# Broadcast B rows in a ring of two groups, with five product tiles and six result tiles

### Which function is being tuned?

```python
def step(h, t):
    delta_t, B_t, x_t, C_t = t
    dA = jnp.exp(delta_t[..., None] * A)          # A: 256 channels x 64 states
    dB = delta_t[..., None] * B_t[:, None, :]
    h = dA * h + dB * x_t[..., None]
    y_t = C_t * jnp.sum(h, axis=-1)
    return (h, y_t)
# then: y + xs * Dp, y * silu(res), @ Wo + bo, residual, norm
# then: x + ffn(norm(x)); x + s5(norm(x)); x + ffn(norm(x)), where ffn takes the top 2 of 8 experts
```

### What does the change do?

B's rows are kept for two groups of four steps (16 KB a partition) and loaded in each half of a turn: eight loads a turn, each released by the products of the group before last. Products get five pairs of tiles, results six, and both rings are indexed by a pair's number over all turns, where before they began anew with each turn. The three rings together take the same room in SBUF as before.

```diff
--- before.py
+++ after.py
@@ -20,8 +20,9 @@
 EPS = 1e-5
 LOWEST = -1e30
 DUOS, DUO_HALF = PAIRS // 2, PAIRS // 4
-D_RING, W_RING, H_RING = 2, 3, 4
-CHUNKS, PER_CHUNK = 4, 4
+D_RING, W_RING, H_RING = 2, 5, 6
+CHUNKS, PER_CHUNK, B_RING = 8, 4, 2
+PER_LOAD = PAIRS // CHUNKS
 SUM_AT = 6
 WEIGH_LAG, SUM_LAG = 3, 6
 ACT_LAG, SILU_LAG, AQ_LAG = 3, 3, 2
@@ -111,11 +112,6 @@
     return k // HALF, (k % HALF) // QUADS, k % QUADS
 
 
-def before_in_ring(duo, ring):
-
-    return duo - ring if duo >= ring else max(d for d in range(DUOS) if d % ring == duo % ring) - DUOS
-
-
 def moe_pe(m, late):
 
     return sorted(([] if late else [(MOE_AT[m], "lg", 0)]) + [(SLOT[f"h{m}_{j}"], "h", j) for j in tiles_in(m, late)]
@@ -213,7 +209,7 @@
         th = sb("th", [128, 2, L]); vh = sb("vh", [128, 2, L]); spa, du, dl = th, th, vh
         xs = sb("xs", [128, 2, L]); sres = sb("sres", [128, 2, L])
         steps_and_b = sb("steps_and_b", [128, L]); cm = sb("cm", [128, 2, L])
-        dr = sb("dr", [128, 2, QUADS, L]); ur = sb("ur", [128, 2, QUADS, L]); br = sb("br", [128, PER_QUAD, L])
+        dr = sb("dr", [128, 2, QUADS, L]); ur = sb("ur", [128, 2, QUADS, L]); br = sb("br", [128, B_RING, PER_CHUNK, L])
         cg = sb("cg", [128, 2, L]); xd = sb("xd", [128, 2, L]); resa = sb("resa", [128, TT, D])
         w = sb("w", [128, W_RING, 2, L]); h = sb("h", [128, H_RING, 2, L])
         y3 = sb("y3", [128, 2, L])
@@ -243,7 +239,7 @@
 
         steps_stored = [sem("steps_stored0"), sem("steps_stored1")]; inputs_stored = [sem("inputs_stored0"), sem("inputs_stored1")]; b_stored = sem("b_stored")
         delta_in = [sem("delta_in0"), sem("delta_in1")]; input_in = [sem("input_in0"), sem("input_in1")]
-        b_in = [sem(f"b_in{c}") for c in range(CHUNKS)]
+        b_in = [sem(f"b_in{c}") for c in range(B_RING)]
         decay_ready = sem("decay_ready"); product_ready = sem("product_ready")
 
         scanned = sem("scanned"); summed = sem("summed"); ys_taken = sem("ys_taken")
@@ -343,14 +339,15 @@
                     sp.wait_ge(product_ready, DUOS * (i - 1) + DUO_HALF * (half + 1))
                 spread_rows(u_rows, i, half, ur, input_in)
 
-            def load_b(i, chunk):
-
+            def load_b(chunk):
+
+                i, n0 = chunk // CHUNKS, chunk % CHUNKS * PER_CHUNK % PER_QUAD
                 sp.wait_ge(b_stored, 16 * i + 16)
-                if not known(i, 1):
-                    sp.wait_ge(product_ready, DUOS * (i - 1) + DUO_HALF + 2 * PER_CHUNK * (chunk + 1))
-                src = b_rows[i].rearrange("(j n) t -> j (n t)", j=QUADS)[:, PER_CHUNK * chunk * L:PER_CHUNK * (chunk + 1) * L]
-                sp.dma_start(br[:, PER_CHUNK * chunk:PER_CHUNK * (chunk + 1), :].rearrange("p n t -> p (n t)"),
-                             src.unsqueeze(0).to_broadcast([32, QUADS, PER_CHUNK * L])).then_inc(b_in[chunk], 16)
+                if not known(chunk, B_RING):
+                    sp.wait_ge(product_ready, PER_LOAD // 2 * (chunk - B_RING + 1))
+                src = b_rows[i].rearrange("(j n) t -> j (n t)", j=QUADS)[:, n0 * L:(n0 + PER_CHUNK) * L]
+                sp.dma_start(br[:, chunk % B_RING, :, :].rearrange("p n t -> p (n t)"),
+                             src.unsqueeze(0).to_broadcast([32, QUADS, PER_CHUNK * L])).then_inc(b_in[chunk % B_RING], 16)
 
             def pre_a(t):
                 i = t.b + 1
@@ -361,8 +358,9 @@
                     sp.dma_start(xnew[:, :, :], x[i].rearrange("(a p) c -> p a c", p=128)).then_inc(x_in, 16)
                 yield SLOT["stepsB"] + 4
                 store_b(t)
-                yield HALF + 18
-                load_b(i, 0)
+                if first:
+                    yield HALF + 18
+                    load_b(0)
                 yield SLOT["dt1"] + 10
                 store_steps(t, 0)
                 store_inputs(t, 0)
@@ -372,11 +370,9 @@
                 yield SLOT["dt1"] + 14
                 store_steps(t, 1)
                 store_inputs(t, 1)
-                for chunk in range(1, CHUNKS - 1):
-                    yield HALF + 18 + 16 * chunk
-                    load_b(i, chunk)
                 if first:
-                    load_b(i, CHUNKS - 1)
+                    yield HALF + 34
+                    load_b(1)
                     load_steps(i, 1)
                     load_inputs(i, 1)
                     load(expert_loads, w1[:, :, :], W1.rearrange("e c h -> c e h"))
@@ -398,8 +394,9 @@
 
             def scan(t):
                 def pair(k):
+                    if k % PER_LOAD == 0 and not (k == 0 and known(t.b, 1)) and (t.pre or k < PAIRS - PER_LOAD):
+                        load_b(CHUNKS * t.b + k // PER_LOAD + 1)
                     if k == 0 and not known(t.b, 1):
-                        load_b(t.b, CHUNKS - 1)
                         load_steps(t.b, 1)
                         load_inputs(t.b, 1)
                 weave(pair, tasks_of(t, pre_a, post, late))
@@ -566,7 +563,7 @@
                         else:
                             pe.wait_ge(ys_taken, 2 * t.b + half)
                     for q in range(QUADS):
-                        ins = nc.tensor.matmul(ys[32 * q:32 * q + 32, :], wsum[:, :], h[:, (2 * group + q // 2) % H_RING, q % 2, :],
+                        ins = nc.tensor.matmul(ys[32 * q:32 * q + 32, :], wsum[:, :], h[:, (DUOS * t.b + 2 * group + q // 2) % H_RING, q % 2, :],
                                                start=(n == 0), stop=(n == PER_QUAD - 1))
                     ins.then_inc(summed, 1)
 
@@ -837,13 +834,14 @@
                         pool.wait_ge(setup_done, 1)
                     if k % HALF == 0:
                         pool.wait_ge(input_in[half], 16 * t.b + 16)
-                    if half == 0 and k % (QUADS * PER_CHUNK) == 0:
-                        pool.wait_ge(b_in[n // PER_CHUNK], 16 * t.b + 16)
-                    freed = before_in_ring(duo, W_RING)
-                    if not known(DUOS * t.b + freed, 0):
-                        pool.wait_ge(scanned, PAIRS * t.b + 2 * freed + 2)
-                    G.tensor_tensor(w[:, duo % W_RING, :, :], ur[:, half, q:q + 2, :],
-                                            br[:, n:n + 1, :].to_broadcast([128, 2, L]), ALU.mult).then_inc(product_ready, 1)
+                    chunk, turn_duo = (PAIRS * t.b + k) // PER_LOAD, DUOS * t.b + duo
+                    if k % PER_LOAD == 0:
+                        pool.wait_ge(b_in[chunk % B_RING], 16 * (chunk // B_RING) + 16)
+                    if not known(turn_duo, W_RING):
+                        pool.wait_ge(scanned, 2 * (turn_duo - W_RING) + 2)
+                    row = n % PER_CHUNK
+                    G.tensor_tensor(w[:, turn_duo % W_RING, :, :], ur[:, half, q:q + 2, :],
+                                    br[:, chunk % B_RING, row:row + 1, :].to_broadcast([128, 2, L]), ALU.mult).then_inc(product_ready, 1)
 
                 weave(pair, [gates(t)] + ([scale_outputs()] if known(t.b, 1) else []) + tasks_of(t, pre_a, post, late))
 
@@ -1142,8 +1140,9 @@
                     if k % 2 == 0:
                         v.wait_ge(product_ready, DUOS * t.b + duo + 1)
                         if not known(DUOS * t.b + duo, H_RING):
-                            v.wait_ge(summed, DUO_HALF * t.b + (duo - H_RING) // 2 + 1)
-                    V.tensor_tensor_scan(h[:, duo % H_RING, k % 2, :], da[duo % D_RING][:, k % 2, :], w[:, duo % W_RING, k % 2, :],
+                            v.wait_ge(summed, (DUOS * t.b + duo - H_RING) // 2 + 1)
+                    turn_duo = DUOS * t.b + duo
+                    V.tensor_tensor_scan(h[:, turn_duo % H_RING, k % 2, :], da[duo % D_RING][:, k % 2, :], w[:, turn_duo % W_RING, k % 2, :],
                                          0.0, ALU.mult, ALU.add).then_inc(scanned, 1)
 
                 weave(pair, [take_sums(t.b, 0, t, HALF + SUM_AT - 1)]
```

### What did one profiled run look like?

One profiled execution on the slowest core, in us unless ns is written; L12 is line 12 of the kernel. 1 busy time (PEld: TensorE's weight loads), 2 busy tenths in 40 slices (PEclk: granted clock), 3 DMA queues, 4 the chain that ended last, 5 costly groups with the idle time before them and its releaser, 6 DMA issues. The chain is left out here.

```text
span 1936.6 us, 18983 instructions
## 1 busy us (share of the span) xinstructions
PE 1377.6 (71%) x5928; PEld 611.6 (32%) x5928; DVE 1522.2 (79%) x2109; ACT 1294.2 (67%) x2285; POOL 1516.6 (78%) x888
## 2 busy tenths in 40 slices
PE   3236458777885787768776778668787778668958
PEld 1001113224332343224332343224332343324535
DVE  3979887887888788897888888888878878895222
ACT  4447567677777777677777777777776867665423
POOL 0899899788897798877898798977998888974212
PEclk8557569889897989889898899889898898869969
DMA  3500500031001400031000400032000320000000
GB/s 102 195 0 25 184 1 1 25 109 71 12 1 31 173 12 1 25 109 71 12 1 25 169 11 11 1 103 102 11 1 25 109 71 6 1 6 1 6 1 6
DMA packets 34140, 88.34 MB, mean 46 GB/s; under 512 B 5363, under 2 KB 20598, under 8 KB 25846
## 3 DMA queue, kind: packets, MB, share of 16 engines
q1 hardware_dynamic: 32454, 87.12, 12.7%
q10 hardware_dynamic: 1584, 0.01, 0.0%
HBM read 75.58 MB, written 11.53 MB: 45 GB/s over the span
## 5 line engine op out<-in xcount | busy, mean ns | idle before, releaser
L1146 DVE TENSOR_TENSOR_SCAN h<-da,w 128x512 f32<-128x512 f32 x1024 | 1193.2, 1208 | 225.6 <-ACT da L736 127.5
L845 POOL TENSOR_TENSOR w<-ur,br 128x1024 f32<-128x1024 f32 x512 | 1197.1, 2362 | 158.5 <-DVE h L1146 146.3
L736 ACT ACTIVATE da<-dr,al 128x511 f32<-128x511 f32 x1024 | 683.4, 689 | 236.0 <-DVE h L1146 233.3
L569 PE MATMUL ys<-h,wsum 128*32 128x512 f32 x2048 | 331.8, 726 | 243.2 <-DVE h L1146 215.4
L502 PE MATMUL bankH<-nT,w 128*128 128x512 f32 x512 | 321.3, 713 | 99.8 <-DVE aq L1085 67.9
L789 POOL TENSOR_TENSOR x<-x,yk 128x512 f32<-128x512 f32 x128 | 163.2, 1275 | 193.2 <-ACT yk L697 175.2
L502 PE MATMUL bankG<-nT,w 128*128 128x512 f32 x512 | 292.8, 656 | 25.5 <-DVE aq L1085 25.5
L515 PEld LDWEIGHTS bankY<-w,aq 128*128 128x128 f32 x2048 | 259.2, 200 | 83.7 <-issue 74.1
L515 PE MATMUL bankY<-w,aq 128*128 128x128 f32 x2048 | 265.9, 286 | 9.7 <-DVE aq L1085 5.1
L697 ACT ACTIVATE yk<-bankY,rt 128x128 f32<-128x128 f32 x512 | 156.0, 365 | 132.7 <-PE bankY L515 112.3
L569 PEld LDWEIGHTS ys<-h,wsum 128*32 128x32 f32 x2048 | 43.6, 116 | 446.5 <-DVE h L1146 406.2
(11 more groups left out here) (178 smaller groups left out, 1040.4 us busy)
## 6 DMA issues: line engine op xcount, KB each, us to landing
br<-b_rows SPq DMA_DIRECT2D x32, 1024.0 KB, 11.7
dr<-d_rows SPq DMA_DIRECT2D x16, 1024.0 KB, 7.7
ur<-u_rows SPq DMA_DIRECT2D x16, 1024.0 KB, 7.5
d_rows<-vh SPq DMA_DIRECT2D x16, 256.0 KB
u_rows<-th SPq DMA_DIRECT2D x16, 256.0 KB
xnew<-in_L_attn_a_x_dram SPq DMA_DIRECT2D x8, 256.0 KB, 3.0
w<-in_L_ffn_W_dram SPq DMA_DIRECT2D x2, 1024.0 KB, 14.6
x<-in_L_attn_a_x_dram SPq DMA_DIRECT2D x8, 256.0 KB, 9.2
```

The lines of the kernel that those rows point to most:

```text
L569: ins = nc.tensor.matmul(ys[32 * q:32 * q + 32, :], wsum[:, :], h[:, (2 * group + q // 2) % H_RING, q % 2, :], start=(n == 0), stop=(n == ...
L736: A(da[duo % D_RING][:, k % 2, 1:L], dr[:, half, q, 1:L], ACT.Exp, scale=nega[:, QUADS * half + q, n:n + 1]).then_inc(decay_ready, 1)
L845: G.tensor_tensor(w[:, duo % W_RING, :, :], ur[:, half, q:q + 2, :], br[:, n:n + 1, :].to_broadcast([128, 2, L]), ALU.mult).then_inc(produ ...
L1146: V.tensor_tensor_scan(h[:, duo % H_RING, k % 2, :], da[duo % D_RING][:, k % 2, :], w[:, duo % W_RING, k % 2, :], 0.0, ALU.mult, ALU.add). ...
```

### What were the times without the change?

| what | value |
|---|---|
| three executions, us | 1941.29, 1937.05, 1941.82 |
| median, us | 1941.29 |
| span of the profiled execution, us | 1936.6 |
| DVE busy, us | 1522.2 (79%) |
| POOL busy, us | 1516.6 (78%) |
| PE busy, us | 1377.6 (71%) |
| ACT busy, us | 1294.2 (67%) |
| DMA moved | 88.34 MB, mean 46 GB/s |

### What was predicted before the run?

The prediction took DVE's scans and POOL's products, in step, to bound the kernel. Gains of 18, 17 and 30 us made 65 us, of which 38 us was kept after the decays' share: 1941 - 38 = 1903 us, between 1868 and 1938.

### Faster or slower?

The edit saved 1.6% of the run time.

The changed kernel takes 1908.53 us (median of 4 runs, 1907.21 to 1909.46). The kernel before took 1941.05 us beside it. The ratio is 0.9839 (95% interval 0.9825 to 0.9853): 32.5 us less, where 38 us less was forecast.

The account below looks back on a forecast made before the run.

Parts of the forecast that it names:

- The waits for sums: DVE's scans waiting for PE's sums to free a result tile: six result tiles take 30 of 39.7 us.
- The serial step at a turn's start: A turn's first product waits for the previous turn's last scan; running index and five tiles save 2.6 us at 7 boundaries, 18 us.
- The rest of the unnamed wait: Remaining 35 us of DVE's "issue" wait, from POOL running too little ahead; half of it, 17 us, counted as gain.
- What is taken back: DVE's wait for ACT's decays takes back some of the 65 us, as ACT becomes the laggard; 38 us kept.
- The 32 more loads: Extra loads of B each land in 11.7 us, within a chunk's 18.9 us of products; no term in the sum.
- The feared case: At turn ends B loads queue, landing in 23.4 us; POOL stands 72 us, total 1975 us; slower by over 0.3%: 0.08.
- The sums' term: Gain from six result tiles on the scans' waits for PE's sums: 30 us before the decays' share.
- The products' terms: Gains on DVE's "issue" waits for POOL's products: 18 us at turn starts and 17 us elsewhere, before the decays' share.

### Why the kernel became faster, and where the prediction failed

The main cause is the results' ring: one or two more pairs of result tiles made the kernel 25 us faster. With four pairs of result tiles, DVE's scans waited 39.7 us in the run for TensorE's sums, which free a tile: three times in most turns, 0.9 to 3.9 us each. TensorE runs one fixed list, in which a sum that is due stands behind the experts' matmuls. The timeline of TensorE and DVE of the kernel before shows one such wait:

```profile
854.30 1.12 PE L502 MATMUL bankG<-nT,w 128*128 128x512 f32 x2
...
855.35 1.07 PE L569 MATMUL ys<-h,wsum 128*32 128x512 f32 x8
...
856.58 1.22 DVE L1146 TENSOR_TENSOR_SCAN h<-da,w 128x512 f32<-128x512 f32 x1 [2.04 <-PE ys L569]
```

The same place in the changed kernel:

```profile
838.60 1.12 PE L499 MATMUL bankG<-nT,w 128*128 128x512 f32 x2
...
839.05 1.22 DVE L1145 TENSOR_TENSOR_SCAN h<-da,w 128x512 f32<-128x512 f32 x1
...
839.65 1.06 PE L566 MATMUL ys<-h,wsum 128*32 128x512 f32 x8
...
842.46 1.22 DVE L1145 TENSOR_TENSOR_SCAN h<-da,w 128x512 f32<-128x512 f32 x1 [1.34 <-ACT da L733]
```

The scan starts before the sum that it used to wait for. Some of that is returned to ACT's decay, two pieces of work on. With the results' ring alone raised from four to six (running index, eight loads of B and three product tiles in both), the kernel went from 1936.6 to 1911.3 us. That is 1.3% of the time, of the 1.6% (32.5 us) that the whole change brought, and five tiles gave the same (1911.6).

Not all of it comes straight from those waits. A turn in the middle of the run is 3.4 us shorter: 2.0 us of this lie after its 60th scan, where the three waits for sums (5.8 us) stood, and 1.4 us lie before it, where no scan waits for a sum in either kernel. There it is TensorE's granted clock that differs. These are the stretch from the 27th to the 33rd scan of a turn, in a view whose third number from the end is the granted clock as a share of full speed (a mean over its two levels, 1.2 and 2.4 GHz), and the scan that starts at its end; first with four pairs of result tiles, then with six (three product tiles in both):

```profile
932.31:944.19 11.88, 10.90 (x30) 4.54 (x28) 9.36 (x20) 8.25 (x13) 11.88 (x6) 0.71 0.32 112
...
944.19 1.22 DVE L1145 TENSOR_TENSOR_SCAN h<-da,w 128x512 f32<-128x512 f32 x1 [2.06 <-ACT da L733]
```

```profile
922.45:932.75 10.30, 9.32 (x31) 3.89 (x28) 9.36 (x20) 8.27 (x13) 10.30 (x5) 0.83 0.36 129
...
932.75 1.22 DVE L1145 TENSOR_TENSOR_SCAN h<-da,w 128x512 f32<-128x512 f32 x1 [0.48 <-ACT da L733]
```

Two of the experts' matmuls in that stretch took 1.91 us together with four pairs and 1.02 us with six, and the wait for ACT's decays behind them fell by 1.58 us. The kernel with four pairs bears this out with its tiles unchanged: in its third turn it was granted 0.83 in this stretch as well, the wait was 0.48 us, and the 60 slots took 104.9 us, where its later turns took 106.3. After the last scan of the run, where no scan can wait, the rest took 168.7 us with four pairs and 166.3 us with six, at a mean clock of 0.875 and 0.893. The first place is 6.9 us over the last five turns, the second 2.4 us: 9.3 of the 23.0 us between the two profiled executions (1931.9 and 1908.9), so the waits for sums have at most 13.7. The added tile brings both parts, since every kernel with five or more pairs was granted the higher clock in this stretch from the third turn on, and with four pairs most turns were not. How a shift of the sums comes to change the granted clock is not shown.

Point by point:

- **The waits for sums: mechanism right, size too small.** The prediction let six result tiles take 30 of 39.7 us. All of it went, and the tiles were worth 25.3 us, most of the result. But the waits explain at most 13.7 of 23.0 us in the two profiled executions; the other 9.3 us, where TensorE's clock was granted higher, the prediction did not have.
- **The serial step at a turn's start: read rightly, worth nothing in a turn.** The prediction said that the first product of a turn waits for the last scan of the turn before, and that DVE loses 2.6 us by it at 7 boundaries, "18 us". The gap was there, and a running index closed it to 0.28 us. But that index alone brought 2.3 us, from 1938.5 to 1936.25, and left a turn as long as it was (221.86 us with and without it). This is the step that failed. It took a wait on the busiest engine for a piece of the path, as the prediction held the kernel to be bound by DVE and POOL in step. In the changed kernel's chain of waits over the whole span TensorE has 27%, POOL 22%, ACT 16% and DVE 13%. At a turn's start the path runs through TensorE: the chain of waits of the changed kernel (start us, us, engine and line) at one such place is

```profile
870.24 1.14 DVE h L1145
871.38 0.04 issue
871.43 1.92 PE ys L566 x8
873.35 1.85 PE bankH L499 x2
875.20 0.86 PE bankG L499 x2
876.05 0.95 PE bankH L499 x2
877.01 0.86 PE bankG L499 x2
877.87 1.80 PE bankY L512 x16
```

  The turn's last scan releases a sum, which goes ahead of the next experts' matmuls, and no scan of the new turn is on that stretch. DVE came to the next experts' product 2.34 us sooner and waited there 2.36 us longer (1.23 us before, 3.59 us with the index alone).
- **The rest of the unnamed wait: cause right, remedy wrong.** It is waiting for products. After the 2.62 us went, gaps of 2.42, 1.27 and 1.20 us in most turns stood in every kernel, with three product tiles or five; only in the first turn did five tiles close the 2.42 us, to 0.19. In the changed kernel POOL and DVE at one of them, by the timeline:

```profile
740.22 1.27 POOL L817 TENSOR_TENSOR cg<-cm,sres 128x512 f32<-128x512 f32 x1
...
741.44 1.26 POOL L820 TENSOR_TENSOR xd<-xd,sres 128x512 f32<-128x512 f32 x1
...
742.66 4.67 POOL L843 TENSOR_TENSOR w<-ur,br 128x1024 f32<-128x1024 f32 x2
...
745.10 3.54 DVE L1145 TENSOR_TENSOR_SCAN h<-da,w 128x512 f32<-128x512 f32 x3 [2.42 <-issue]
```

  The first of the two products ends 2.36 us after 742.66, at 745.02, and the scan starts at 745.10. POOL had two gates to make just before and was not ahead by even one pair. It could not use its five tiles: its waits for a free tile fell by 125.5 us, from 146.3 to 20.8 us in the list of waits, while its other waits rose. Those for ACT's weighted outputs, ahead of the expert sums in its own list, went from 175.2 to 228.9 us, and those for DVE's norm statistics from 28.7 to 59.9 us. With the product tiles alone raised (four result tiles in both) its waits for a free tile fell by 92.3 us, from 128.0 to 35.7, and the four largest others rose by 90.7 us together. The 17 us that the prediction gave to "POOL running too little ahead" are in no turn from the third on. With four result tiles the two more product tiles brought 6.7 us by the medians, 1936.6 to 1929.9; the profiled executions end 3.3 us apart, and the gain lies in the first two turns. With six the two kernels differ by 2.8 us and the intervals of their ratios overlap, so that part isn't settled. Why the first two turns gain is open.
- **What is taken back: size near, address half right.** The prediction allowed 27 of 65 us, for ACT's decays, with no working for the 27. Of 59.2 us of DVE's waits that went, 30.5 came back: 10.5 at the decays, 14.8 at TensorE's experts' matmuls and 5.2 at `sq`, DVE's product for the diagonal layer, which waits for TensorE too.
- **The 32 more loads: right.** With the running index, eight loads of B a turn took 1936.6 us and four took 1936.25. The feared case, a landing of 23.4 us behind other transfers, did not come: the longest took 12.7 us, against 18.9 us of products. The 11.7 us that the prediction took for each load was the median of two groups, two loads a turn at some 12 and 14 us behind other rows and two at 5 to 6; with one load in eight behind those rows the median is 5.0 us.

So 38 us was near 32.5 by luck, with an error in each direction. The sums' term, some 17 us after the share taken back, was in truth 25, in part by a clock that the prediction did not have. The products' terms, some 20 us after that share, were in truth a few us that no later turn repeats.

The Trainium skill (Perfetto Trace Analysis, section Optimization Strategy) says that the same gap repeating on the engine that should be saturated can mean too little room for the next tile. The waits for sums, three in most turns, agree: 25.3 us by one or two tiles. The gaps of 2.42, 1.27 and 1.20 us repeat as regularly, and two more product tiles left them standing from the second turn on.

### What carries over to other kernels?

Before a gap is counted, follow each side to the next point where engines meet: if the other engine is what arrives last there, the gap is only moved, as 2.34 us were here at a turn's start, to within 0.02 us. Count the tiles of each ring in the order in which the two engines' lists use them, and give room to the ring whose releaser stands behind foreign work in its list; here one more pair of result tiles was worth 25 us, and two more of products only a few us. A ring can't put an engine ahead that another wait in its own list holds back: a fall in its wait for tiles with an equal rise in its other waits is the sign (92.3 us and 90.7 us here). And compare a stretch where the cause can't act, and the clock granted there, before the whole gain is put down to the wait that went: here 9.3 of 23.0 us lay in such stretches.

### What was not expected of the hardware?

Doubling the broadcast loads of B, from 88.34 to 121.90 MB in all, while POOL and DVE are each busy for about 79% of the span, did not slow an instruction that can be seen: a product takes 2.362 and 2.364 us, a scan 1.208 and 1.206 us. Turns repeat closely: two turns of the kernel before and two of the one with five product tiles and four result tiles, with different loads in them, are 443.83 and 443.82 us long. And a change of buffers alone moved TensorE's mean granted clock over the span of a profiled execution, from 0.842 with four pairs of result tiles to 0.848 with six, and its busy time from 1380.0 to 1359.4 us with the same 5928 matmuls.
